# Layer 3's input transposed by 32x32 blocks on VectorE and through memory instead of by TensorE

## The diff under test

In the first half, after a unit's result has been stored to `mid`, VectorE transposes the tile that held it (`tail`) in place in 32x32 blocks (`x_blocks`), and a DMA stores it to a second memory tensor, `turned` (`turn_x`). In the second half a DMA loads `turned` so that the blocks land as columns (`load_x_T` with `blocks_T`): this gives x transposed, with its features in another order, and the rows of Wq, Wk and Wv of L2 are put in that order on the host. The load moves runs of 96 numbers (384 bytes). ScalarE takes the high half from this SBUF tile and reorders as it copies (`by_t`, `nodes`), and GpSimd, not VectorE, subtracts for the low half. The step `x_T` on TensorE is gone, with its PSUM bank use. ELU's exponential of the unit 3 later waits for the store of `turned` before it writes the same `tail` buffer. `x` is still loaded from `mid` for the residual sum. All five lists of steps, with the bank numbers, are ordered anew.

Steps by list: PE 16 `x_T` taken out, `warm` 56 to 61 (each 5 small matmuls on a blank tile; the first group of them 25 to 26 steps); DVE `x_T_low` 32 to 16, `x_blocks` 16 put in; POOL `x_T_low` 16 put in; SP `turn_x` 16 put in, `load_x_T` 16 to 32; ACT the same steps in another order.

```diff
+        s_xb, d_xb, g_xTl = sems("s_xb", NTAIL), sem("d_xb"), sem("g_xTl")
+        blocks_T = lambda ap: ap.rearrange("(q r) (b n) -> (r b) q n", q=4, b=4)
+        by_q = lambda ap: ap.rearrange("p (q n) -> p q n", q=4)
+        by_t = lambda ap: ap.rearrange("p (q t c) -> p t q c", q=4, t=KT)
+        nodes = lambda ap: ap.rearrange("p t (q c) -> p t q c", q=4)
+        x_low = lambda v: (g_xTl, v - GRAPHS + 1) if half(v) else (d_xTl, v + 1)
...
             def load_x_T(v):
                 if v >= NXT:
-                    sp.wait_ge(d_xTl, v - (NXS if v >= NTAIL + NXS else NXT) + 1)
-                dma(x_T_tile(v), I["xT"][v]).then_inc(s_xT[v % NXT], 16)
+                    sp.wait_ge(*x_low(v - (NXS if v >= NTAIL + NXS else NXT)))
+                if half(v):
+                    sp.wait_ge(s_xb[(v - GRAPHS) % NTAIL], 16 * ((v - GRAPHS) // NTAIL + 1))
+                    dma(by_q(xT[:, (v - NTAIL) % NXS, :]), blocks_T(turned[v - GRAPHS])).then_inc(s_xT[v % NXT], 16)
+                else:
+                    dma(x_T_tile(v), I["xT"][v]).then_inc(s_xT[v % NXT], 16)
+
+            def turn_x(v):
+                sp.wait_ge(d_xb, v + 1)
+                dma(turned[v], tail[:, v % NTAIL, :]).then_inc(s_xb[v % NTAIL], 16)
...
-            def x_T(v):
-                if v == GRAPHS:
-                    pe.wait_ge(s_ident, 16)
-                pe.wait_ge(s_x[v % NX], 16 * (v // NX + 1))
-                if ("x_T", v) in freed:
-                    pe.wait_ge(*freed["x_T", v])
-                ps = bank["x_T", v]
-                for t in range(KT):
-                    done = tr(ps[:, t * 128:(t + 1) * 128], x[:, v % NX, t * 128:(t + 1) * 128], ident[:, :])
-                done.then_inc(p_xT, 1)
...
             def q_T_01(v):
-                pe.wait_ge(d_xTl, v + 1)
+                pe.wait_ge(*x_low(v))
...
                 s = v % NXT
+                act.wait_ge(s_xT[s], 16 * (v // NXT + 1))
                 if half(v):
-                    act.wait_ge(p_xT, v - GRAPHS + 1)
-                    av(xTh[:, :, s, :], t3(bank["x_T", v]), ACT.Copy).then_inc(a_xTh, 1)
+                    av(nodes(xTh[:, :, s, :]), by_t(xT[:, (v - NTAIL) % NXS, :]), ACT.Copy).then_inc(a_xTh, 1)
...
@@ elu_exp on ScalarE
-                if v >= NTAIL:
+                if NTAIL <= v < NTAIL + GRAPHS:
+                    act.wait_ge(s_xb[v % NTAIL], 16 * (v // NTAIL))
+                elif v >= NTAIL:
                     act.wait_ge(s_st[v % NTAIL], 16 * (v // NTAIL))
...
@@ x_T_low on VectorE
-                whole = t3(bank["x_T", v]) if half(v) else x_T_tile(v)
-                vec.tensor_tensor(xTl[:, :, s, :], whole, xTh[:, :, s, :], ALU.subtract).then_inc(d_xTl, 1)
+                vec.tensor_tensor(xTl[:, :, s, :], x_T_tile(v), xTh[:, :, s, :], ALU.subtract).then_inc(d_xTl, 1)
...
+            def x_blocks(v):
+                dve.wait_ge(s_st[v % NTAIL], 16 * (v // NTAIL + 1))
+                t_ = tail[:, v % NTAIL, :]
+                vec.transpose(t_, t_).then_inc(d_xb, 1)
...
             def residual(v):
-                if half(v):
-                    pool.wait_ge(p_xT, v - GRAPHS + 1)
-                else:
-                    pool.wait_ge(s_x[v % NX], 16 * (v // NX + 1))
+                pool.wait_ge(s_x[v % NX], 16 * (v // NX + 1))
...
+            def x_T_low(v):
+                pool.wait_ge(a_xTh, v + 1)
+                s = v % NXT
+                g.tensor_tensor(nodes(xTl[:, :, s, :]), by_t(xT[:, (v - NTAIL) % NXS, :]), nodes(xTh[:, :, s, :]),
+                                ALU.subtract).then_inc(g_xTl, 1)
...
@@ on the host
+        if name in ("L2_gnn_Wq", "L2_gnn_Wk", "L2_gnn_Wv"):
+            a = a.reshape(4, KT, 32, D).transpose(1, 2, 0, 3).reshape(D, D)
...
+    turned = nc.dram_tensor("turned", (GRAPHS, NODES, D), mybir.dt.float32, kind="Internal").ap()
```

More of the change, by code:

```diff
@@ L32 @@
[L32 to L36, removed]
@@ new lines @@
+warm@23:1 warm@24:1 warm@25:1 q_T_01@1:1 qk_T_2@1:5 k_T_01@1:3 v_proj@0:0 v_proj@1:5 scores@0 k_T_01@3:3 qk_T_2@3:1
+q_T_01@3:2 probs_T1@0 probs_T0@0 v_proj@2:4 scores@1 context@0:3 v_proj@3:5 out_proj@0:4 qk_T_2@5:2 probs_T0@1
+probs_T1@1 q_T_01@5:3 context@1:0 scores@2 y_T@0:5 k_T_01@5:1 h_proj@0:5 out_proj@1:4 probs_T0@2 probs_T1@2
+gate_proj@0:3 v_proj@4:1 src_dst@0:2 scores@3 context@2:4 y_T@1:5 q_T_01@7:1 logits2@0:5 logits1@0:2 logits0@0:0
+v_proj@5:4 h_proj@1:3 out_proj@2:1 gate_proj@1:4 qk_T_2@7:2 gat_probs_T2@0:1 y_T@2:5 probs_T1@3 probs_T0@3
@@ new lines @@
+y_T@18:0 gat_probs_T2@16:1 v_proj@21:4 o_back@15:5 logits2@17:0 gat_probs_T0@16:3 gat_probs_T1@16:1 h_proj@18:2
+out_proj@19:1 probs_T1@20 probs_T0@20 logits1@17:4 logits0@17:0 gat_probs_T2@17:2 gate_proj@18:5 weighted_T@16:2
+context@20:3 scores@21 src_dst@18:5 y_T@19:1 v_proj@22:2 h_proj@19:5 o_back@16:0 logits0@18:3 logits2@18:1
+gat_probs_T0@17:4 qk_T_2@23:2 k_T_01@23:5 q_T_01@23:2 out_proj@20:0 probs_T0@21 src_dst@19:5 logits1@18:1 probs_T1@21
+gat_probs_T1@17:4 gat_probs_T2@18:2 gate_proj@19:3 gat_probs_T0@18:4 scores@22 weighted_T@17:3 context@21:5
@@ new lines @@
+v_proj@25:2 h_proj@22:4 out_proj@23:1 probs_T0@24 gat_probs_T1@20:5 logits0@21:2 probs_T1@24 gate_proj@22:0
+context@24:4 weighted_T@20:5 scores@25 gat_probs_T2@21:3 v_proj@26:5 q_T_01@27:0 o_back@20:1 src_dst@22:4 y_T@23:3
+qk_T_2@27:5 gat_probs_T1@21:2 logits0@22:3 logits2@22:4 logits1@22:0 probs_T0@25 probs_T1@25 gat_probs_T0@21:1
+h_proj@23:5 out_proj@24:2 k_T_01@27:1 weighted_T@21:4 context@25:5 scores@26 src_dst@23:2 o_back@21:4 y_T@24:0
+gat_probs_T1@22:1 gate_proj@23:5 v_proj@27:3 gat_probs_T0@22:2 logits1@23:4 logits2@23:5 logits0@23:1
@@ new lines @@
+gat_probs_T2@22:0 h_proj@24:3 gate_proj@24:0 out_proj@25:3 probs_T0@26 probs_T1@26 v_proj@28:2 scores@27
+weighted_T@22:0 context@26:3 src_dst@24:4 y_T@25:1 gat_probs_T0@23:5 o_back@22:0 q_T_01@29:2 h_proj@25:4
+gat_probs_T1@23:5 probs_T1@27 probs_T0@27 logits0@24:2 logits1@24:0 logits2@24:3 gat_probs_T2@23:5 out_proj@26:1
+qk_T_2@29:4 k_T_01@29:5 context@27:0 weighted_T@23:4 scores@28 src_dst@25:0 gat_probs_T1@24:4 o_back@23:5
+gate_proj@25:3 v_proj@29:0 y_T@26:4 logits1@25:5 logits0@25:1 logits2@25:2 gat_probs_T0@24:3 gat_probs_T2@24:0
@@ new lines @@
+x_T_high@8 gat_exp1@0 gat_probs_T_out2@0 probs_T_out1@3 probs_T_out0@3 y_T_high@2 gat_probs_T_out1@0
+gat_probs_T_out0@0 qk_out_2@7 att_exp1@4 weighted_T_out@0 att_exp0@4 context_high@3 x_T_high@9 elu_exp@0
+probs_T_out0@4 leaky1@1 leaky0@1 gate_tanh@1 probs_T_out1@4 h_tanh@2 gat_exp2@1 gat_exp3@1 k_out_01@7 context_high@4
+gat_exp0@1 leaky2@1 gat_exp1@1 gate_tanh@2 gat_probs_T_out1@1 att_exp0@5 x_T_high@10 gat_exp4@1 y_T_high@3 att_exp1@5
+gat_exp5@1 gat_probs_T_out0@1 q_out_01@9 h_tanh@3 leaky1@2 leaky2@2 gat_probs_T_out2@1 leaky0@2 probs_T_out1@5
@@ new lines @@
+probs_T_out0@5 gat_exp4@2 gat_exp5@2 context_high@5 gat_exp2@2 gat_exp3@2 weighted_T_out@1 gat_exp0@2
+gat_probs_T_out1@2 y_T_high@4 gat_exp1@2 att_exp1@6 gat_probs_T_out2@2 leaky2@3 att_exp0@6 x_T_high@11 elu_exp@1
+gat_probs_T_out0@2 gat_exp4@3 leaky1@3 h_tanh@4 leaky0@3 probs_T_out1@6 probs_T_out0@6 gat_exp5@3 qk_out_2@9
+gat_exp2@3 gat_exp3@3 weighted_T_out@2 context_high@6 gat_exp0@3 gat_exp1@3 gate_tanh@3 att_exp0@7 att_exp1@7
+gat_probs_T_out0@3 elu_exp@2 k_out_01@9 gat_probs_T_out2@3 y_T_high@5 leaky0@4 gat_probs_T_out1@3 leaky1@4
@@ new lines @@
+weight_high1@8 weight_high0@8 y_T_high@11 x_T_high@16 gat_probs_T_out2@9 weight_high2@8 context_high@12
+gat_probs_T_out1@9 att_exp0@13 h_tanh@11 leaky2@10 leaky1@10 att_exp1@13 gat_exp4@10 weight_high0@9 gate_tanh@10
+k_out_01@15 gat_exp5@10 leaky0@10 probs_T_out1@13 gat_exp2@10 probs_T_out0@13 gat_exp3@10 weight_high1@9
+gat_probs_T_out2@10 gat_exp0@10 gat_exp1@10 weighted_T_out@9 weight_high2@9 context_high@13 y_T_high@12 att_exp1@14
+att_exp0@14 leaky1@11 elu_exp@9 leaky2@11 h_tanh@12 x_T_high@17 gat_probs_T_out1@10 gat_exp2@11 leaky0@11 gat_exp3@11
@@ new lines @@
+gat_exp4@11 probs_T_out0@14 gat_exp5@11 probs_T_out1@14 gat_probs_T_out0@10 gat_exp0@11 gat_probs_T_out2@11
+gat_exp1@11 weighted_T_out@10 weight_high0@10 weight_high2@10 context_high@14 att_exp0@15 y_T_high@13 att_exp1@15
+elu_exp@10 gat_probs_T_out1@11 q_out_01@17 h_tanh@13 x_T_high@18 leaky0@12 leaky2@12 leaky1@12 gate_tanh@11
+probs_T_out0@15 weight_high1@10 gat_probs_T_out0@11 probs_T_out1@15 x_T_high@19 gat_exp4@12 k_out_01@17 gat_exp5@12
+gat_exp0@12 gat_exp1@12 qk_out_2@17 gat_exp2@12 gat_probs_T_out2@12 gat_exp3@12 weighted_T_out@11 att_exp0@16
@@ new lines @@
+gat_exp4@14 gat_exp5@14 h_tanh@15 gat_exp2@14 gat_exp3@14 weighted_T_out@13 gat_exp0@14 context_high@17 gat_exp1@14
+gat_probs_T_out2@14 att_exp0@18 att_exp1@18 gat_probs_T_out1@14 y_T_high@16 elu_exp@13 leaky1@15 leaky2@15
+probs_T_out0@18 gat_probs_T_out0@14 probs_T_out1@18 x_T_high@22 h_tanh@16 gate_tanh@14 gat_exp2@15 gat_exp4@15
+gat_exp5@15 gat_exp3@15 context_high@18 weighted_T_out@14 att_exp0@19 leaky0@15 gat_probs_T_out2@15 att_exp1@19
```

(93 more changed lines are left out.)

551 lines of the change are left out of this document (218 added, 333 removed).

## What the kernel has to compute

```python
# L0 and L2 (6 heads of 64), seq_inputs = x
q, k, v = heads(x @ Wq + bq), heads(x @ Wk + bk), heads(x @ Wv + bv)
probs = softmax(q @ k.T / 8 + where(adj, 0, -9e15))
x = layernorm(x + (probs @ v) @ Wf + bf)
# L1 and L3 (12 heads of 32), feat_in = x
h = x @ W                                   # per head
attn = leaky(tanh(h) @ w_src + (tanh(h) @ w_dst).T, 0.2)
attn = softmax(where(adj, attn, -999))
o = elu(attn @ h + b)
gate = sigmoid(x @ H_w.T + H_b)
x = layernorm(x + gate * o + (1 - gate) * x)
```

## The kernel as it stood

| | before |
|---|---|
| time, median of 3 runs | 536.73 us (536.70 to 537.36) |
| the profiled execution: its own time | 537.1 us |
| its span on the slowest core (core 3) | 535.2 us (cores 532.6 to 535.2) |
| TensorE busy | 521.1 us, 97% |
| ScalarE busy | 476.2 us, 89% |
| VectorE busy | 465.7 us, 87% |
| GpSimd busy | 298.4 us, 56% |
| granted TensorE clock, mean of core 3 | 0.995 |
| share of the chain that ended last, by engine | PE 86%, DMA 5%, ACT 5%, DVE 1%, POOL 1% |

### One profiled run, no edit

How to read it: one execution, slowest core, us unless ns; L and a number is a source line. 1 busy time by engine, 2 the same in 40 slices (tenths; PEclk the granted TensorE clock), 3 DMA queues, 4 the chain that set the end, 5 groups by cost and what they waited for, 6 DMA issues and landing times.

```text
span 535.2 us, 15990 instructions; the slowest of 8 cores (532.6 to 535.2 us)
## 1 busy us (share of the span) xinstructions
PE 521.1 (97%) x5160; PEld 483.8 (90%) x5160; DVE 465.7 (87%) x1268; ACT 476.2 (89%) x1765; POOL 298.4 (56%) x482
## 2 busy tenths in 40 slices
PE   8999999999999999999999999999999999999993
PEld 8989989999999999999999999999999999998772
DVE  3576898989989999989999899898989889899986
ACT  4666899998899999999998999998899799999893
POOL 0035637574565576665655655667565528577652
PEclk9999999999999999999999999999999999999997
DMA  7985012220211210102101010001100111000001
GB/s 194 229 255 135 2 33 76 76 61 3 61 47 31 59 33 21 34 29 61 32 31 32 18 31 18 32 32 32 31 18 16 33 32 33 16 19 15 19 32 61
DMA packets 19266, 27.06 MB, mean 51 GB/s; under 512 B 3504, under 2 KB 18736, under 8 KB 19184
## 3 DMA queue, kind: packets, MB, share of 16 engines
q1 hardware_dynamic: 19184, 26.03, 17.4%
HBM read 19.44 MB, written 6.29 MB: 48 GB/s over the span
## 4 chain that ended last, share of the span: by engine, by line
PE 86%; DMA 5%; ACT 5%; issue 1%; DVE 1%; SPq 1%; POOL 1%; POOLq 0%; ACTq 0%; DVEq 0%
PE W L601 12%; PE W L602 12%; PE W L603 12%; PE W L764 7%; PE W L592 5%; PE W L594 5%; PE W L593 5%; PE S L682 5%; PE W L778 4%; PE W L703 4%; PE W L754 4%; PE S L689 4%; DMA xT<-in_xT 3%; ACT L L909 2%; PE W L721 2%; PE W L788 2%
## 5 line engine op out<-in xcount | busy, mean ns | idle before, releaser
L909 ACT ACTIVATE L<-W,mG 128x128 f32<-128x128 f32 x384 | 141.3, 418 | 2.7 <-DVE mG L1089 2.1
L1185 POOL TENSOR_TENSOR pT<-pT,rT 128x384 f32<-128x384 f32 x64 | 53.6, 855 | 99.6 <-DVE rT L1007 99.5
L909 ACT ACTIVATION_READ_ACCUMULATOR L<-W,mG 128x1 f32 x384 | 98.0, 259 | 0.0
L1080 DVE COPY_PREDICATED_SCALAR W<-nota,masked 128x512 f32 x96 | 70.9, 744 | 11.0 <-ACT W L898 10.5
L1201 POOL TENSOR_TENSOR hw<-th,rows 128x768 f32<-128x768 f32 x32 | 59.1, 1845 | 37.7 <-ACT th L893 37.0
L860 ACT ACTIVATE pT<-S,mT 128x128 f32<-128x128 f32 x192 | 69.5, 404 | 1.0 <-DVE mT L1000 0.8
L1089 DVE TENSOR_REDUCE mG<-W 128x4 f32<-128x512 f32 x96 | 65.1, 681 | 1.1
L917 ACT ACTIVATE ptG<-W 128x512 f32<-128x512 f32 x96 | 59.6, 638 | 5.5 <-PE W L764 5.2
L898 ACT ACTIVATE W<-W 128x512 f32<-128x512 f32 x96 | 57.2, 619 | 1.1 <-PE W L754 0.8
L764 PE MATMUL W<-ident,L 128*128 128x128 f32 x384 | 57.1, 274 | 0.8 <-ACT L L909 0.5
L1000 DVE CUSTOM_DVE_ANT_0 S<-S,nota 128x128 f32<-128x128 f32 x192 | 49.9, 316 | 1.7 <-PE S L682 1.6
(11 more groups left out here) (167 smaller groups left out, 1877.7 us busy)
## 6 DMA issues: line engine op xcount, KB each, us to landing
x<-in_x SPq DMA_DIRECT2D x16, 192.0 KB, 3.5
mid<-tail SPq DMA_DIRECT2D x16, 192.0 KB, 2.4
x<-mid SPq DMA_DIRECT2D x16, 192.0 KB, 2.6
out<-tail SPq DMA_DIRECT2D x16, 192.0 KB, 2.0
xT<-in_xT SPq DMA_DIRECT2D x13, 192.0 KB, 3.5
ws<-in_L_gnn_Wq SPq DMA_DIRECT2D x6, 192.0 KB, 5.6
ws<-in_L_gnn_Wk SPq DMA_DIRECT2D x6, 192.0 KB, 6.2
ws<-in_L_gnn_Wv SPq DMA_DIRECT2D x6, 192.0 KB, 7.0
```

The costliest lines, as they stand in the source:

```text
L909: done = av(L[:, v % NL, a, :], bank[f"logits{t}", v][:, i * 128:(i + 1) * 128], ACT.Exp, bias=mG[:, v % NG, a:a + 1], accum_out=lG[:, v % ...
L1080: vec.copy_predicated(four(bank[f"logits{t}", v][:, :]), nota[:, v % GRAPHS, :].unsqueeze(1).to_broadcast([128, GB, 128]), masked[:, :].un ...
```

## Forecast, written ahead of the run

TensorE was taken to bound the kernel between 200 and 400 us: 7.9 us of transposes removed, less some 2 us for tight neighbours and GpSimd's queue, gave about -5.7 us, so 531.0 us, range 527.0 to 536.0 us.

## Measured

Slower: a run takes 0.65% more time than it did.

The changed kernel takes 540.88 us (median of 6 runs) against 536.72 us for the kernel before (6 runs in the same comparison): the ratio is 1.0065, 95% interval 1.0042 to 1.0087. It is slower by about 3.5 us, where 5.7 us less was forecast.

What follows compares the result with a forecast made beforehand.

Steps and rivals of the forecast that it cites:

- the sum: All engines: 7.9 us off TensorE's path at best, less some 2 us, leaving about -5.7 us.
- The gain on TensorE: TensorE, second half: removing 48 transposes of x frees 7.9 us busy time, about 0.49 us per unit for 16 units.
- The deduction of 2 us for tight neighbours: Some 2 us off the gain: ScalarE, 93 to 94% busy, becomes nearly as tight; GpSimd's slower subtraction queues ahead of attention's work.
- The block transpose: VectorE, first half: 16 block transposes, each estimated as one pass over 128x384, about 0.55 us, cancelling the subtractions taken out.
- GpSimd's subtraction: GpSimd gets 16 subtractions of about 1.02 us, 16 us in all, while busy only six tenths of the time.
- the reload: Load ending the way through memory: each landing some 2.6 us, data needed about 16 units later, so it should hide.
- The way the prediction named for a slower end: VectorE, first half: multi-pass block transposes (1.6 us each) and held `tail` buffers; ends near 541 us; chance of slower 0.11.

## Looking back

### Why the prediction was wrong

**The main cause.** The change also reordered the first 60 us of every list, where nothing of the new mechanism runs, and that start costs more than the mechanism gains. With the old order put back for the first 70 us, and every part of the mechanism kept, the kernel took 535.14 us, 0.9964 of the kernel before (0.9952 to 0.9976), against 1.0065 for the change as made: about 1% of 537 us, 5.4 us, between them. The other way round, the kernel before with only the new start took 1.0124 of its time. TensorE's work falls 4.3 us behind there between 30 and 51 us, on the mean of the cores. About half of this is shown to be two late loads: the DMA queue issues the transposed input of unit 6 at 29.5 to 31.3 us, by core, instead of 22.0 to 23.2 us, and ScalarE's list has the copy of that input ahead of exponentials that TensorE waits for. With a block of bias rows and a weight loaded earlier, which also were late, the changed kernel still took 1.0063; with the inputs of units 6 and 7 moved ahead as well, it took 1.001, and the lag at 51 us was 2.3 instead of 4.6 us. In the trace of that last run the chain goes over the load of a weight first used after 200 us on four cores, and on the other four over the second part of the adjacency, issued some 15 us later than in the kernel before; no run took this other half apart.

**The step that failed: the sum counted only the operations.** The prediction added up operations removed, added and moved, and left out of the sum that all five lists are ordered anew. The missing term is +5.4 us by putting the old start into the changed kernel, and +6.7 us by putting the new start into the kernel before, where up to 0.6 us are lost at the place at which the two orders meet. It was within reach: in the kernel before, the DMA queue's list has load_x_T@6 ahead of weight0@5, in the changed one behind weight0@6, whose load waits until weight 3 has left the staging buffer. And in the first 35 us the DMA engines of the kernel before were busy for 0.87 of the time, so a load put later could not be expected to catch up:

```profile
0.00:35.00 35.00, 32.57 (x325) 30.51 (x326) 17.71 (x59) 19.85 (x53) 3.56 (x7) 1.00 0.87 218
```

**The gain on TensorE was mis-sized.** The prediction took 7.9 us of busy time as what 48 transposes cost. Three of them hold up the next stage by 0.33 us (the median distance from the first instruction of x_T to that of the stage behind it), 5.2 us for 16 units, because the end of each overlaps what follows. Of this the changed kernel gained 4.6 us and the one with the old start 4.7 us between 212 and 466 us. The Trainium skill says in Trainium Kernel Development and Optimization, section Performance Expectations, that matmul busy time is a bad metric for how close a kernel is to roofline, because matmuls are pipelined. The traces fit the reason given: 7.9 us busy, 4.6 to 4.7 us gained. Even with the old start the kernel came out only 1.9 us faster, a third of the 5.7 us forecast: 1.8 us of the gain were lost again before 212 us, and 0.6 us after 466 us.

**The deduction of 2 us for tight neighbours did not show in the new order.** The prediction took 2 us off because ScalarE and VectorE would become nearly as tight as TensorE. Between 200 and 300 us ScalarE did rise from 94.20 to 95.97 us busy and VectorE from 93.44 to 96.10 us, yet TensorE stayed at 99.89 us, and nearly all of the 5.2 us was gained. In the old order it was otherwise: with the transposes left out, ready inputs loaded in their place and the old order kept, TensorE's busy time fell to 98.70 and 98.13 us of 100 and the kernel took 1.0047 of the time before. But in that run VectorE also had some 4 us more work, as its 16 subtractions, now from SBUF, took 798 ns on average instead of 545 ns. So it is not shown what a shorter TensorE alone gives in the old order.

**The parts that held.** The block transpose took 558 ns against 545 estimated, GpSimd's subtraction 1012 ns against 1019, the reload 2.7 us against 2.6, and ScalarE and GpSimd never stood idle for it. The way the prediction named for a slower end, a transpose of several passes and held `tail` buffers, did not happen in the changed kernel, where a block transpose took the time of one pass and the longest wait for the second store is 0.6 us. That the 541 us given for it lie beside the measured 540.88 us is chance; buffers held for the second store did stall the exponentials, by up to 4.9 us at a time, when the mechanism was put into the old orders, which took 571.03 us, part of it by a granted clock of 0.93 to 0.94 on half of the cores.

**What stays open.** Of the 5.9 us that the changed kernel is behind at 212 us, 1.3 us came after the start, between 51 and 212 us; with the old start it was 1.8 us there. Whether the 16 block transposes and second stores cost this or the new order of that part does was not separated. Nor was it found what costs the changed kernel, with either start, 0.6 us more than the kernel before behind 466 us, or what makes up the second half of the lag at the start.

### What to carry to other kernels

When a change brings new operations and new orders, cost them apart: walk the first 50 us of the DMA list and of the engine behind it step by step, and ask of every copy whether its load is earlier or later than it was, since an in-order list turns one late load into a stop for all that follow. Move one load at a time: the chain of the trace named the bias rows on every core, but loading them earlier, together with a weight, gained nothing. Take the worth of a removed matmul stage from the distance between the starts of stages, not from its busy time. When a run leaves work out to price it, look whether what stands in its place costs another engine the same. And before a change is given up, put the untouched stretch back to its old order: here that turned 0.65% slower into 0.36% faster.

### What the runs showed of the hardware

A short stop of TensorE can cost more than itself. After a stop of 2.81 us, until 54.05 us, the matmuls of the changed kernel on core 6 were spaced at 0.32 us until 57.6 us and at 0.18 us behind it; the granted clock was 0.50 and then 1.00, the lower and the full one of the two clock levels (1.2 and 2.4 GHz). First the same chain as above, later, then the busy time of one microsecond:

```profile
55.96 0.32 PE W L622
...
57.56 0.21 PE W L621
57.77 0.18 PE W L622
```

```profile
56.00:57.00 1.00, 1.00 (x4) 1.00 (x4) 1.00 (x3) 0.13 (x1) 0.74 (x4) 0.50 0.08 16
```

This happened on three cores, which had stopped for 1.90, 2.81 and 3.04 us at about 50 us; on the other five, stopped for 1.09 to 1.88 us, the granted clock stayed at 1.00 in that stretch (core 3: 8.75 us busy of the 10). It makes the cores differ further, and the slowest core of that execution is one of the three. The length of the stop alone does not tell: a stop of 2.23 us at 34 us on core 1 brought no fall.

VectorE's subtraction of two 128x384 tiles that both lie in SBUF took longer while GpSimd worked. In the run without transposes, of the 128 in the second half over the eight cores, the 32 that ran beside no GpSimd instruction of over 0.3 us took 0.54 us on average, the 96 others 0.88 us, and the longest 2.08 us. With one of the two tiles in PSUM, in the kernel before, they took 0.54 and 0.55 us.

A load in 512 runs of 384 bytes landed in 2.7 us, a load of the same 192 KB in whole rows of 1536 bytes in 2.5 us, both with the DMA engines under a fifth busy.
